# Attention of a fused transformer block: q's low half moved forward on VectorE, v's bias folded into the output bias, first q and k ahead of the second y

## The diff under test

Three things change. On VectorE, the low half of q of chunk i + 1 is computed directly behind the two parts of the row maximum, ahead of o's low half and v's low half; k's low half and its two copies stay where they were. The bias of v, which was added per chunk to the normalised output o (two ScalarE instructions with a bias, two VectorE instructions), is multiplied through the output weights once, ahead of the loop, by 8 small products, and added to the output's bias; per chunk one ScalarE copy and one VectorE subtraction over both halves of the width remain. On ScalarE, the high half of chunk 1's y stands behind the high halves of chunk 0's q and k.

```diff
+        bv2 = small[:, 123:125].bitcast(F16).rearrange("p (k h) -> p k h", k=KC)
+        bv_sum = small[:, 125:127]
...
             pe.wait_ge(s["w_ready"], 12)
+            for m in range(2):
+                for wp in range(2):
+                    col = (m * 2 + wp) * 2
+                    for k in range(KC):
+                        mm(ps[:, 6, col:col + 2], w16(ATTN_W, wp, (3 * KC + k) * D + m * 128), bv2[:, k, :],
+                           start=(k == 0), stop=(k == KC - 1))
...
                 if c >= 1:
                     act.wait_ge(s["wo_mm"], c)
-                for m in range(KC):
-                    last = fn(oh_[:, 0, m, :], o_f[:, m, :], ACT.Identity, bias=ab[:, 2, m:m + 1])
-                last.then_inc(s["o_hi"], 1)
+                fn(oh_[:, 0, :, :], o_f, ACT.Copy).then_inc(s["o_hi"], 1)
...
-            for c in range(2):
-                y_high(c)
+            y_high(0)
...
-                if 2 <= i + 2 < NA:
+                if i + 2 < NA:
                     y_high(i + 2)
...
-                v.tensor_scalar(bias[:, 0:6], bias[:, 0:6], SQ, None, ALU.mult)
+                link(v.tensor_scalar(bias[:, 0:6], bias[:, 0:6], SQ, None, ALU.mult))
+                link(v.tensor_copy(bv2[:, :, 0], ab[:, 2, :]))
+                v.tensor_tensor(bv2[:, :, 1], ab[:, 2, :], bv2[:, :, 0], ALU.subtract)
...
             selectors()
+
+            dve.wait_ge(s["qk_mm"], 1)
+            link(v.reduce_sum(bv_sum, ps[:, 6, 0:8].rearrange("p (m n) -> p m n", m=2), AX.X))
+            v.scalar_tensor_tensor(ab[:, 3, :], bv_sum, 1 / (SQ * SA), ab[:, 3, :], ALU.mult, ALU.add)
...
                     v.tensor_tensor(mxb[:, 32:64], mx, mxb[:, 0:32], ALU.subtract).then_inc(s["mx"], 1)
+                if i + 1 < NA:
+                    qk_low(i + 1, 0, qh)
                 if 0 <= i - 2 < NA:
                     dve.wait_ge(s["o_hi"], i - 1)
-                    for m in range(KC):
-                        last = v.scalar_tensor_tensor(oh_[:, 1, m, :], o_f[:, m, :], ab[:, 2, m:m + 1],
-                                                      oh_[:, 0, m, :], ALU.add, ALU.subtract)
-                    last.then_inc(s["o_lo"], 1)
+                    v.tensor_tensor(oh_[:, 1, :, :], o_f, oh_[:, 0, :, :], ALU.subtract).then_inc(s["o_lo"], 1)
...
                 if i + 1 < NA:
-                    qk_low(i + 1, 0, qh)
                     qk_low(i + 1, 1, kh)
                     k_parity(i + 1)
```

## The program it belongs to

```python
def _L0_attn_ref(x, Wq, bq, Wk, bk, Wv, bv, Wo, bo):
    q = (x @ Wq.T + bq).reshape(b, s, h, hd).transpose(0, 2, 1, 3)
    k = (x @ Wk.T + bk).reshape(b, s, h, hd).transpose(0, 2, 1, 3)
    v = (x @ Wv.T + bv).reshape(b, s, h, hd).transpose(0, 2, 1, 3)
    scores = jnp.einsum('bhqd,bhkd->bhqk', q, k) / math.sqrt(hd)
    scores = jnp.where(causal, scores, -jnp.inf)
    attn = jax.nn.softmax(scores, axis=-1)
    out = jnp.einsum('bhqk,bhkd->bhqd', attn, v)
    return out.transpose(0, 2, 1, 3).reshape(b, s, d) @ Wo.T + bo
...
x = x + _L0_attn_ref(_L0_cond_ref(x, ...), ...)
x = x + _L0_ffn_ref(_L0_cond2_ref(x, ...), ...)
```

## Baseline

| quantity | value |
|---|---|
| median of 3 runs | 2573.88 us (2572.51 to 2575.08) |
| the profiled execution's own time | 2570.97 us |
| span of its trace | 2569.1 us |
| PE busy over the span | 2382.1 us (93%) |
| DVE busy over the span | 1214.0 us (47%) |
| ACT busy over the span | 1099.3 us (43%) |
| 605 to 820 us, 215 us of attention: PE, DVE, ACT busy | 192.59, 197.03, 138.72 us |

### Its profile

One profiled execution on the slowest core, in us unless ns is written; L12 is line 12 of the kernel. 1 busy time (PEld: TensorE's weight loads), 2 busy tenths in 40 slices (PEclk: granted clock), 3 DMA queues, 4 the chain that ended last, 5 costly groups with the idle time before them and its releaser, 6 DMA issues.

```text
span 2569.1 us, 52142 instructions
## 1 busy us (share of the span) xinstructions
PE 2382.1 (93%) x18863; PEld 1567.2 (61%) x18880; DVE 1214.0 (47%) x2301; ACT 1099.3 (43%) x2097; POOL 120.3 (5%) x144
## 2 busy tenths in 40 slices
PE   6999999987988999999999999997999999589976
PEld 2444688876777444444448888883444444467764
DVE  5553455447998442332324333334344341965542
ACT  3553454434665432332323333322343333686750
POOL 0000000004331000000000000000000000000000
PEclk9999999998999999999999999998999999589995
DMA  3330111012332220210100000002111100033225
GB/s 116 99 98 33 46 50 49 21 34 63 88 98 59 98 104 25 74 58 25 58 26 33 29 13 12 12 17 86 46 33 33 49 16 0 0 126 123 89 45 128
DMA packets 145081, 142.00 MB, mean 55 GB/s; under 512 B 74608, under 2 KB 129904, under 8 KB 138416
## 3 DMA queue, kind: packets, MB, share of 16 engines
q1 hardware_dynamic: 128720, 84.01, 11.0%
q0 software_dynamic: 6864, 47.98, 5.5%
q10 hardware_dynamic: 9360, 8.13, 1.3%
HBM read 96.04 MB, written 39.85 MB: 53 GB/s over the span
## 4 chain that ended last, share of the span: by engine, by line
PE 82%; DVE 6%; ACT 4%; DMA 3%; issue 2%; SPq 2%; POOL 1%; ACTq 0%; DVEq 0%; POOLq 0%
PE ps L623 30%; PE ps L640 24%; PE ps L872 13%; PE ps L983 3%; PE ps L861 3%; PE ps L971 3%; PE ps L1006 1%; DMA arena<-arena 1%; PE ps L705 1%; DMA arena<-eout_d 1%; DVE arena L1735 1%; SPq L491 1%; PE ps L737 1%; ACT misc L1135 1%; DVE arena L1595 1%
## 5 line engine op out<-in xcount | busy, mean ns | idle before, releaser
L623 PE MATMUL ps<-xh,arena 128*128 (+1 forms) x5376 | 907.5, 312 | 18.3 <-DVE xh L1386 10.4
L640 PE MATMUL ps<-misc,arena 128*128 128x256 f16 (+1 forms) x4128 | 728.5, 313 | 11.2 <-DVE misc L1454 7.9
L623 PEld LDWEIGHTS ps<-xh,arena 128*128 (+1 forms) x5376 | 527.2, 98 | 289.7 <-issue 26.5
L640 PEld LDWEIGHTS ps<-misc,arena 128*128 (+1 forms) x4128 | 403.7, 98 | 225.7 <-issue 11.7
L1458 DVE SCALAR_TENSOR_TENSOR misc<-ps,misc 128x256 f16<-128x256 f32 (+1 forms) x480 | 254.7, 531 | 543.6 <-ACT misc L1067 542.8
L1067 ACT ACTIVATE misc<-ps 128x256 f16<-128x256 f32 (+1 forms) x480 | 224.7, 469 | 554.5 <-PE ps L623 554.5
L872 PE MATMUL ps<-arena 128*128 128x512 f16 x1536 | 332.8, 379 | 0.0
L872 PEld LDWEIGHTS ps<-arena 128*128 128x128 f16 x1536 | 149.7, 98 | 179.7
L1669 DVE TENSOR_TENSOR arena<-misc,arena 128x512 f16<-128x512 f32 x128 | 88.6, 692 | 254.6 <-ACT arena L1205 254.6
L1452 DVE TENSOR_TENSOR arena<-ps,misc 128x256 f32<-128x256 f32 (+1 forms) x208 | 105.1, 505 | 146.1 <-ACT misc L1063 145.1
L1204 ACT ACTIVATE misc<-ps,bias 128x512 f32<-128x512 f32 x128 | 87.7, 685 | 188.2 <-PE ps L872 181.2
(11 more groups left out here) (228 smaller groups left out, 2006.0 us busy)
## 6 DMA issues: line engine op xcount, KB each, us to landing
wstage<-in_m_w POOLq DMA_DIRECT2D x16, 1024.0 KB, 5.1
arena<-src_d SPq DMA_DIRECT2D x64, 256.0 KB, 3.8
src_d<-misc SPq DMA_DIRECT2D x24, 512.0 KB, 3.1
wstage<-in_c_wi POOLq DMA_DIRECT2D x6, 1024.0 KB, 5.8
wstage<-in_r_w POOLq DMA_DIRECT2D x5, 1024.0 KB, 5.5
eout_d<-misc SPq DMA_DIRECT2D x80, 64.0 KB, 1.9
arena<-eout_d ACTq DMA_DIRECT2D x4, 1280.0 KB, 17.3
cexp_d<-misc SPq DMA_DIRECT2D x18, 256.0 KB, 2.5
```

Source lines behind the costliest of these rows:

```text
L623: last = mm(ps[:, bank, col:col + p.n], weight(off, half, g, wp, k * F + f * 128), xh[:, xp, k, ds(start, p.n)], start=(k == 0 and n == 0) ...
L640: last = mm(ps[:, 4 + 2 * half + m, 0:p.n], weight(place[0], half, 2 if p.gated else 1, wp, f * D + m * 128), hid[:, st % 4, hp, 0:p.n], s ...
```

## Forecast, written ahead of the run

With the wait for q's copy gone, the loop through xin's load was taken to bound attention: 13 x 0.66 = 8.6 us, of which 8 us taken and nothing from the start, giving 2566 us, range 2558 to 2572 us.

## On the chip

Run time stayed within half a per cent, down by 0.26%.

The changed kernel takes 2564.63 us (median), the kernel before 2570.78 us in the same comparison; the ratio is 0.9974, with a 95% interval of 0.9963 to 0.9985. It is faster by 0.26% (0.15% to 0.37%). One of the eight runs of the changed kernel took 3200.04 us, at a granted clock of 0.735 where the other seven have 0.954 to 0.956, and the ratio is taken without it (median of the seven 2564.29 us). Three of the eight runs of the kernel before are those of its table above; the five others have a median of 2568.94 us, so the kernel before itself moves from one set of runs to the next by nearly as much as the gain. The profiled execution of the changed kernel took 2562.7 us.

What follows compares the result with a forecast made beforehand.

Steps and rivals of the forecast that it cites:

- The limit that was removed: In attention, TensorE's 17.4 us wait in 10 chunks for q's copy vanishes, as that copy starts some 3 us earlier.
- the 1.0 to 1.4 us that the prediction allowed: On VectorE, o's low half as one instruction instead of 2.05 us, gaining 0.6 to 1 us per chunk.
- a second ring: Attention loop from xin's load through ScalarE and x1's store to the next load: caps the gain at 13 x 0.66 = 8.6 us.
- The estimate for the ring: One chunk where that loop is tight: 735.67 - 721.49 = 14.18 us, against a mean of 14.84 us over 13 chunks.
- The step that was too kind: Start of attention: no gain taken, VectorE being occupied by its own preparation until q's turn, plus two small folded-bias instructions.
- The strongest way to slower: SyncE's queue: earlier q copies crowd xin loads, lengthening the loop half a microsecond, about 2580 us; chance of slower 0.06.

## Review

### Why the prediction was right

The prediction said 2566 us, 8 us faster, because two limits lie close together inside the attention. The measured gain is 6 us, a ratio of 0.9974 (0.9963 to 0.9985). The mechanism was right. That the time came within 1.4 us is in part luck, because the kernel before ran at 2570.78 us in the comparison and not at the 2573.88 us from which the prediction counted. That the two traced executions differ by 8.3 us is luck too, since 3.3 us of it arose ahead of the attention.

**The limit that was removed.** Before, TensorE waited 17.4 us in 10 chunks for the block-diagonal copy of q, since q's low half stood behind the low halves of o and v on VectorE. The prediction took this wait to vanish, and it did. The measure is the 13 chunk-to-chunk spacings, from one start of x1's low half to the next, in the middle of the attention. With only q's low half moved forward they fell from 192.97 to 185.02 us in all. With only v's bias folded they fell to 184.70 us, and with both to 184.74 us. So each part alone is enough, and the two do not add up. Folding v's bias shortened o's low half to 0.96 us a chunk, a little below the 1.0 to 1.4 us that the prediction allowed.

**The limit that took over, the main cause of the size.** The prediction said that the gain would stop at a second ring, at about 14.18 us a chunk, and give 8.6 us instead of the 17 us of wait. The ring goes from the load of the residual input xin over its bias and the exponentials on ScalarE, x1's high and low half and the store of x1 to the next load. Measured were 14.21 us a chunk and 8.2 us. ScalarE's wait for xin rose from 8.2 to 17.7 us. With the load of xin put ahead of the store in the changed kernel, which opens the ring, ten of the 13 chunks took 13.55 or 13.56 us (177.17 us over the 13) and the kernel took 2554.48 us, against 2574.71 us for the kernel before in that comparison. With the same move in the kernel before, the 13 spacings stayed at 192.69 us. Before the change the copy of q was the limit; after it the ring is.

**The estimate for the ring.** The prediction's 14.18 us was a single spacing between two waits of ScalarE for xin. After the change the spacings run from 13.70 to 15.24 us, so a single turn is no hard floor. That the mean of 14.21 us lies beside it is partly luck.

**The step that was too kind.** The prediction took nothing from the start of the attention, because there VectorE is held up by its own preparation. The stretch from the first sum of y (GpSimd's sum of the attention's two inputs) to chunk 0's x1 grew by 2.3 us and the last two chunks by 0.4 us, which is why the attention gains 5.5 us and not 8.2. q's low half for chunk 0 was not late: it started 10.91 us after the first sum of y, 11.17 us before. But the copy of q took longer. Before (issue on SyncE, then the first matmul of the scores):

```profile
587.36 2.74 SPq L491 DMA_DIRECT2D arena<-arena  x4
...
592.04 0.63 PE L722 MATMUL ps<-arena 128*128 128x128 f16 x4 [6.51 <-DMA arena<-arena]
```

After:

```profile
583.81 2.74 SPq L493 DMA_DIRECT2D arena<-arena  x4
...
589.97 0.63 PE L724 MATMUL ps<-arena 128*128 128x128 f16 x4 [7.71 <-DMA arena<-arena]
```

From issue to scores it is 4.68 us before and 6.16 us after. The scores start 16.76, 16.77 and 16.76 us after the first sum of y in the three traced kernels without the folded bias, and 17.97, 18.61 and 19.53 us in the three with it. So the fold goes with a start that is 1.2 to 2.8 us later. The traces show which part of the copy is late. Its four transfers report their landing in 64 parts. Without the fold all 64 had landed 4.2 us after the issue. In the changed kernel 62 had landed after 4.2 us (by 588.02 us), the last two only at 589.31 and 589.52 us, and the scores followed 0.45 us later, as they did before. In the two other traces with the fold the last two parts are late in the same way. In all three traces with the fold a packet of 16 KB from the queue that the profile calls "instruction" falls into the copy (in the changed kernel at 586.52 us, for 1.56 us); in the three without it none does. The DMA queues from 586 to 593 us before (its one instruction packet, at 586.07 us, is ahead of the copy) and from 582 to 591 us after (packets, MB, share):

```profile
q14 instruction: 1, 0.01, 0.5%
```

```profile
q8 instruction: 1, 0.02, 1.1%
```

That this packet delays the two parts is read from the times; no run tests it alone, and why the fold brings it into the copy is not shown.

The other 1.1 us lie in the matmuls behind it, which ran longer at the lower of the two clock levels (1.2 of 2.4 GHz): after, TensorE sat idle for 7.7 us, and the granted clock was 0.50 from 592 to 594 us and 0.66 on the mean to 596 us, with the scores begun at 590 us; before, it sat idle for 6.5 us, and the clock was 0.50 and 0.72 in the same two stretches, with the scores begun only at 592 us. The change need not be the reason. The 24 matmuls behind the scores took 2.84 us before and 3.96 us after, but also 3.79 us with q's low half moved alone and 4.00 us with the load of xin moved in the kernel before; in both the scores start as early as before.

**The strongest way to slower.** The feared crowding, with q's earlier copies lengthening the ring by half a microsecond, did not come: 14.21 us a chunk is below the 14.84 us before.

**Order of y.** This is the third part of the change, the high halves of chunk 0's q and k ahead of the second y. With v's bias folded alone, q's low half for chunk 0 starts 11.79 us after the first sum of y, and in the whole change 10.91 us, so that part gives back 0.9 us once. It was not run by itself.

### What to carry to other kernels

A wait in the profile is worth only the distance to the next limit, not its own length: here 17.4 us of wait was worth 8.2 us. Look for a second wait that already shows in some iterations, follow its ring once round in the timeline, and compare its turn with the mean iteration. When two remedies each exceed that distance, the cheaper one is enough; here q's low half moved forward alone reached the same spacing, without the later start that came with the folded bias.

### What the runs showed of the hardware

The two instructions of o's low half, whose two inputs both lie in SBUF, take 0.87 us together with no sum of GpSimd beside them, and 2.03 or 2.53 us beside GpSimd's sums. From the timeline of the kernel before:

```profile
711.99 2.03 DVE L1595 SCALAR_TENSOR_TENSOR arena<-arena,bias 128x256 f16<-128x256 f32 x2
...
712.50 2.43 POOL L310 TENSOR_TENSOR arena<-arena,gates 128x512 f32<-128x512 f32 x2
```

```profile
803.28 0.87 DVE L1595 SCALAR_TENSOR_TENSOR arena<-arena,bias 128x256 f16<-128x256 f32 x2
```

At 803 us no sum of y is left to make, and the same two instructions take less than half the time. The low halves of q and k, which read one input from PSUM, show no such difference. In the kernel before, four of them took 1.66 us with a sum on GpSimd beside the first two (730.03 to 731.30 us), and 1.66 us with none beside them:

```profile
730.37 1.66 DVE L1564 SCALAR_TENSOR_TENSOR arena<-ps,bias,arena 128x256 f16<-128x256 f32 x4
...
746.27 1.66 DVE L1564 SCALAR_TENSOR_TENSOR arena<-ps,bias,arena 128x256 f16<-128x256 f32 x4
```

The Trainium skill says in "SBUF — State Buffer", section "SBUF: two separate sides", that VectorE operations with two SBUF inputs and GpSimd operations that read SBUF share a pair of ports which one of them holds for a whole instruction while the other is blocked. The trace agrees in what it costs: 2.03 us beside GpSimd's sums, 0.87 us without them, and no change for the operation with one input from PSUM.
